# The load stage of a graph network laid out anew: finer first pieces, other places for diagonals, bound and high halves

**Profile.** One profiled execution on the slowest core, in us unless ns is written; L12 is line 12 of the kernel. 1 busy time (PEld: TensorE's weight loads), 2 busy tenths in 40 slices (PEclk: granted clock), 3 DMA queues, 4 the chain that ended last, 5 costly groups with the idle time before them and its releaser, 6 DMA issues.

```text
span 392.4 us, 4974 instructions
## 1 busy us (share of the span) xinstructions
PE 372.8 (95%) x1860; PEld 189.2 (48%) x1860; DVE 157.8 (40%) x381; ACT 151.8 (39%) x186; POOL 17.1 (4%) x28
## 2 busy tenths in 40 slices
PE   6999969787899999999999999999999999999995
PEld 6554525234445544544544444455554565555553
DVE  4779785839711113241115144045455221120212
ACT  1998949656044325423422000113324240320501
POOL 2101010000000000000000301010111000000000
PEclk9999989999999999999999999999999999999999
DMA  7975556500524456454300000000000010010101
GB/s 271 378 259 220 208 214 216 189 25 28 215 76 158 195 214 232 197 160 150 119 2 0 0 0 0 3 0 2 0 0 0 3 53 2 0 53 2 53 2 53
DMA packets 10178, 38.76 MB, mean 99 GB/s; under 512 B 944, under 2 KB 6064, under 8 KB 6064
## 3 DMA queue, kind: packets, MB, share of 16 engines
q1 hardware_dynamic: 10160, 38.51, 26.9%
HBM read 36.41 MB, written 2.10 MB: 98 GB/s over the span
## 4 chain that ended last, share of the span: by engine, by line
PE 86%; DVE 9%; issue 2%; DMA 1%; ACT 1%; POOL 0%; DVEq 0%; POOLq 0%; ACTq 0%; SPq 0%
PE acc L936 18%; PE acc L937 17%; PE acc L938 17%; PE acc L888 10%; PE acc L962 6%; PE acc L965 3%; DVE at_lo L540 3%; PE acc L976 3%; PE work L882 2%; PE work L855 1%; DMA ring<-in_adj_t 1%; PE acc L1013 1%; PE work L996 1%; PE work L1106 1%; DVE zT L569 1%
## 5 line engine op out<-in xcount | busy, mean ns | idle before, releaser
L936 PE MATMUL acc<-at_lo,z_hi 128*128 128x512 f16 (+1 forms) x256 | 97.0, 379 | 0.0
L937 PE MATMUL acc<-at_hi,z_lo 128*128 128x512 f16 (+1 forms) x256 | 97.0, 379 | 0.0
L938 PE MATMUL acc<-at_hi,z_hi 128*128 128x512 f16 (+1 forms) x256 | 97.0, 379 | 0.0
L938 PEld LDWEIGHTS acc<-at_hi,z_hi 128*128 128x128 f16 x256 | 25.1, 98 | 30.2
L936 PEld LDWEIGHTS acc<-at_lo,z_hi 128*128 128x128 f16 x256 | 25.2, 99 | 28.1 <-issue 0.7
L937 PEld LDWEIGHTS acc<-at_hi,z_lo 128*128 128x128 f16 x256 | 25.1, 98 | 27.9 <-issue 0.3
L540 DVE SCALAR_TENSOR_TENSOR at_lo<-ring,ascale,at_hi 128x2048 f16<-128x2048 f32 x16 | 37.5, 2346 | 2.0 <-ACT at_hi L321 2.0
L321 ACT ACTIVATE at_hi<-ring,ascale 128x2048 f16<-128x2048 f32 x16 | 31.9, 1991 | 4.8 <-DVE mm L593 4.8
L888 PE MATMUL acc<-ring,z_lo 128*128 128x512 f32 x64 | 30.2, 614 | 2.9 <-DMA ring<-in_adj_t 2.9
L962 PE MATMUL acc<-at_hi,z_hi 128*128 128x512 f16 x128 | 30.8, 380 | 0.0
L368 ACT ACTIVATE ring<-ring 128x2048 f32<-128x2048 f32 x16 | 30.4, 1901 | 0.5 <-DMA ring<-in_adj 0.5
(11 more groups left out here) (188 smaller groups left out, 390.5 us busy)
## 6 DMA issues: line engine op xcount, KB each, us to landing
ring<-in_adj_t SPq DMA_DIRECT2D x16, 1024.0 KB, 4.8
ring<-in_adj SPq DMA_DIRECT2D x16, 1024.0 KB, 4.8
xs<-in_x SPq DMA_DIRECT2D x3, 512.0 KB, 10.6
out<-xs SPq DMA_DIRECT2D x3, 512.0 KB, 2.9
xs<-in_x SPq DMA_DIRECT2D x2, 256.0 KB, 3.6
w7s<-in_L_gnn_W SPq DMA_DIRECT2D x1, 256.0 KB, 2.6
out<-xs SPq DMA_DIRECT2D x1, 256.0 KB, 2.2
out<-xs SPq DMA_DIRECT2D x2, 128.0 KB, 2.0
```

What stands on the lines that cost most here:

```text
L936: nc.tensor.matmul(out_, zh, b, start=first, stop=False)
L937: nc.tensor.matmul(out_, zl, a, start=False, stop=False)
L938: return nc.tensor.matmul(out_, zh, a, start=False, stop=last)
```

**Timings so far.**

| what | value |
|---|---|
| time before, median (lowest to highest) | 396.69 us (394.49 to 398.28) |
| profiled execution: its time, its span | 394.2 us, 392.4 us |
| TensorE, VectorE, ScalarE busy over the span | 372.8 us (95%), 157.8 us (40%), 151.8 us (39%) |
| the same from 0 to 100 us | 84.98, 72.87, 70.89 us |
| granted TensorE clock, 50 to 60 us (40 to 50, 60 to 70) | 0.83 (1.00, 1.00) |
| TensorE's first product of layer 1 / first f16 product of layer 2 | 10.80 us / 96.28 us |
| adj_t block, from issue to landing | 4.8 us |

**Computes.**

```python
def gcn_layer(adj, x, w):
    return relu(adj @ (x @ w))

def L1(x, adj, W):
    adj_hat = adj + eye(n)
    d = adj_hat.sum(axis=1) ** (-0.5)
    return relu((d[:, None] * adj_hat * d[None, :]) @ x @ W)

h = maximum(layernorm(x), 0.0)
z = h
for w in (W1, W2, W3, W4, W5, W6):     # 256-128-128-64-128-128-256
    z = gcn_layer(adj, z, w)
x = x + z
h = maximum(layernorm(x), 0.0)
x = x + L1(h, adj, W)
```

**Change tried.** Pieces of x: the first two blocks become a piece each (they still come in one transfer), so six pieces in place of five, and the first adj_t block is loaded before the second x transfer. TensorE starts with 8 warming products in place of 12 and does not wait for the bf16 constants. The order of `transposes` and `first_z` among the columns changes with the pieces, and so do the places of `hT_copy` on ScalarE and of `ln_stats`, `centred` and `z1_scaled` on VectorE. The weight norms are taken in bf16, with a slack of 1.02 in place of 1.01, one block later on ScalarE. The diagonals are formed ahead of low halves 4, 6 and 10 (before: 8, 8 and 11). The absolute values of the last two blocks have another place, so they wait for one group of row sums less. ScalarE writes the last two high halves before it waits for the bound; VectorE takes low half 13 before the tail, the evacuations ahead of the bound and of low halves 14 and 15; TensorE takes the last adj_t block by itself and the first small product ahead of the third bank's last columns.

```diff
@@ -33,7 +33,7 @@
 
 EXPONENT = 0x7F800000
 TINY = 1e-30
-R_SLACK = 1.01
+R_SLACK = 1.02
 TO_HALF = 2.0 ** -14
 EPS = 1e-5
 
@@ -129,7 +129,7 @@
         abs_h = [flat(t, 1, BF16) for t in (z_hi, z_lo)]
         hT = at_hi[:, :, N - IT:N].bitcast(F32)
         diag = w7s[:, :, :].bitcast(BF16)
-        absw = at_lo[:, NC - 1, 0:4 * (3 * P + Q)].bitcast(F32)[:, 0:3 * P + Q]
+        absw = at_lo[:, NC - 1, 0:3 * P + Q].bitcast(BF16)
         slot3 = ring[:, 3, :].bitcast(F16)
         again = (ring[:, 0, :], ring[:, 2, :])
         w7_halves = slot3[:, 0:4 * D].rearrange("p (s h n) -> p s h n", s=2, h=2)
@@ -144,7 +144,9 @@
         y1 = ring[:, 2, :].bitcast(F16).rearrange("p (s c f) -> p s c f", s=2, c=NC)
 
         def abs_of(c):
-            return at_lo[:, c + CG, :].bitcast(BF16) if c < NC - CG else abs_h[c % 2]
+            if c in (NC - 4, NC - 3):
+                return abs_h[c % 2]
+            return at_lo[:, c + CG if c < NC - CG else 2 * NC - 3 - c, :].bitcast(BF16)
 
         def z1_of(c):
             return z1_h[c // (NC // 2)][:, c % (NC // 2), :]
@@ -156,8 +158,8 @@
 
         last4 = [acc[:, 2 * IT:2 * IT + D], acc[:, 3 * IT:3 * IT + D], work[:, 2, 0:D], work[:, 3, 0:D]]
 
-        pieces = ((0, 2), (2, 4), (4, 8), (8, 12), (12, 16))
-        x_in = [sem(f"x_in{p}") for p in range(len(pieces))]
+        pieces = ((0, 1), (1, 2), (2, 4), (4, 8), (8, 12), (12, 16))
+        x_in = [sem(f"x_in{p}") for p in range(len(pieces) - 1)]
         row_in = [sem(f"row_in{s}") for s in range(CG)]
         w_first = sem("w_first")
         w_in = sem("w_in")
@@ -223,7 +225,7 @@
         @block.sync
         def _(sp):
             def load_x(p):
-                a, b = pieces[p]
+                a, b = (0, pieces[1][1]) if p == 0 else pieces[p + 1]
                 sp.dma_start(xs[:, a:b, :], x_v[:, a:b, :]).then_inc(x_in[p], 16)
 
             def load_columns(c):
@@ -231,8 +233,8 @@
 
             load_x(0)
             sp.dma_start(W1, w1.rearrange("(h p) n -> p h n", p=P)).then_inc(w_first, 16)
+            load_columns(0)
             load_x(1)
-            load_columns(0)
             load_columns(1)
             load_x(2)
             load_columns(2)
@@ -310,7 +312,7 @@
 
                 act.wait_ge(row_in[c % CG], 16 * (c // CG) + 16)
                 if c >= NC - 2:
-                    act.wait_ge(r_mm, 4)
+                    act.wait_ge(r_mm, 3)
                 nc.scalar.activation(abs_of(c), ring[:, c % CG, :], ACT.Abs,
                                      accum_out=rowsum[:, c:c + 1]).then_inc(abs_done, 1)
 
@@ -330,20 +332,23 @@
             hT_copy(0)
             hT_copy(1)
             column_sums(0)
-            for c in range(NC - 2):
+            for c in range(NC - 1):
                 column_sums(c + 1)
-                if c == NC - 3:
-                    tab_copy(2)
-                    column_sums(NC - 1)
+                if c == 0:
+                    hT_copy(2)
                 high_halves(c)
-                if c == 0:
+                if c == 1:
                     act.wait_ge(w_in, 16 * W_LOADS)
                     nc.scalar.activation(absw, wts[:, 2 * P:5 * P + Q], ACT.Abs).then_inc(absw_done, 1)
-                if c in (1, 5, 9):
-                    hT_copy((c + 7) // 4)
+                if c in (0, 5, 9):
+                    hT_copy({0: 3, 5: 4, 9: 5}[c])
                 if c == 8:
                     tab_copy(0)
                     tab_copy(1)
+                if c == NC - 3:
+                    tab_copy(2)
+            tab_copy(3)
+            high_halves(NC - 1)
 
             def z_bank(l, it, width):
 
@@ -374,11 +379,7 @@
                 nc.scalar.activation(zT[:, :], work[:, it, :], ACT.Relu).then_inc(mid_relu, 1)
 
             act.wait_ge(z_scale, 1)
-            high_halves(NC - 2)
-            tab_copy(3)
-            hi(1, 0, P)
-            high_halves(NC - 1)
-            for it in range(1, G):
+            for it in range(G):
                 hi(1, it, P)
             for l in range(2, 5):
                 act.wait_ge(z_scale, l)
@@ -493,7 +494,7 @@
             def ln_stats(p):
 
                 a, b = pieces[p]
-                dve.wait_ge(x_in[p], 16)
+                dve.wait_ge(x_in[max(p - 1, 0)], 16)
                 for c in range(a, b):
                     last = nc.vector.bn_stats(stat[:, c - a, :], xs[:, c, :])
                 step(last)
@@ -506,7 +507,7 @@
             def centred(p):
 
                 a, b = pieces[p]
-                if p >= 3:
+                if p >= 4:
                     dve.wait_ge(hT_mm, p - 1)
                 for c in range(a, b):
                     last = nc.vector.tensor_scalar(h_c[c // CG % 2][:, c % CG, :], xs[:, c, :], t16[:, c:c + 1], 0.0,
@@ -536,7 +537,7 @@
 
                 dve.wait_ge(a_hi, c + 1)
                 if c >= CG:
-                    dve.wait_ge(r_mm, c // CG)
+                    dve.wait_ge(r_mm, c // CG if c < NC - 2 else 5)
                 nc.vector.scalar_tensor_tensor(out=at_lo[:, c, :], in0=ring[:, c % CG, :], scalar=ascale[:, c:c + 1],
                                                in1=at_hi[:, c, :], op0=ALU.mult, op1=ALU.subtract).then_inc(a_lo, 1)
 
@@ -636,53 +637,54 @@
                     last = nc.vector.tensor_reduce(cnorm[:, l:l + 1], work[:, 2, n:n + width], AX.X, ALU.max)
                 last.then_inc(norm_read, 1)
 
-            ln_stats(0)
-            centred(0)
-            ln_stats(1)
-            centred(1)
+            for p in range(2):
+                ln_stats(p)
+                centred(p)
             z1_scaled(0)
+            ln_stats(2)
+            centred(2)
             column_scale(0)
-            ln_stats(2)
             z1_scaled(1)
             column_scale(1)
-            centred(2)
-            for c in range(NC - 3):
-                if c == 8:
+            ln_stats(3)
+            centred(3)
+            z1_scaled(2)
+            for c in range(NC - 2):
+                if c == 4:
                     diagonals(0)
+                if c == 6:
                     diagonals(1)
-                if c == 11:
+                if c == 10:
                     diagonals(2)
-                if c % 4 == 2:
-                    z1_scaled((c + 6) // 4)
+                if c == 2:
+                    weight_norms()
+                if c % 4 == 2 and c < 12:
+                    z1_scaled(c // 4 + 3)
                     if c == 6:
                         z1_maximum(0)
                 low_halves(c)
-                if c == 1:
-                    weight_norms()
                 if c in (3, 7):
-                    ln_stats((c + 9) // 4)
-                    centred((c + 9) // 4)
+                    ln_stats(c // 4 + 4)
+                    centred(c // 4 + 4)
                 column_scale(c + 2)
                 if c == 10:
                     z1_maximum(1)
-            column_scale(NC - 1)
             diagonals(3)
-            own_maxima()
             dve.wait_ge(tab_ready, 1)
             evacuate(1, 0, True)
-            bounds()
-            low_halves(NC - 3)
+            own_maxima()
             dve.wait_ge(tab_ready, 2)
             evacuate(1, 1, True)
-            lo(1, 0, P)
+            bounds()
             low_halves(NC - 2)
             dve.wait_ge(tab_ready, 3)
             evacuate(1, 2, True)
+            lo(1, 0, P)
             lo(1, 1, P)
-            low_halves(NC - 1)
-            lo(1, 2, P)
             dve.wait_ge(tab_ready, 4)
             evacuate(1, 3, True)
+            lo(1, 2, P)
+            low_halves(NC - 1)
             lo(1, 3, P)
             more_bounds()
             dve.wait_ge(z_split, 4)
@@ -860,7 +862,7 @@
                 pe.wait_ge(xm_done, p + 1)
                 if p > 0:
                     pe.wait_ge(hT_done, p)
-                if p == 4:
+                if p == 5:
                     pe.wait_ge(tab_ready, 2)
                 for c in range(a, b):
                     for h in range(2):
@@ -910,18 +912,17 @@
             def tab_rows(g):
 
                 pe.wait_ge(diag_ready, g + 1)
-                if g < 2:
-                    pe.wait_ge(hT_done, 4)
-                else:
-                    pe.wait_ge(hT_done, 5)
+                pe.wait_ge(hT_done, 5 if g < 2 else 6)
+                if g == 3:
+                    pe.wait_ge(tab_ready, 2)
                 nc.tensor.matmul(work[:, TAB_BANK[g], :], onesb[:, :], diag[:, g % 2, :], start=True,
                                  stop=True).then_inc(tab_mm, 1)
 
             def weight_norm_products():
 
                 pe.wait_ge(absw_done, 1)
-                nc.tensor.matmul(work[:, 2, 0:2 * P + Q], ones[:, :], absw[:, 0:2 * P + Q], start=True, stop=True)
-                nc.tensor.matmul(work[:, 2, 2 * P + Q:3 * P + Q], ones[0:Q, :], absw[0:Q, 2 * P + Q:3 * P + Q],
+                nc.tensor.matmul(work[:, 2, 0:2 * P + Q], onesb[:, :], absw[:, 0:2 * P + Q], start=True, stop=True)
```

(26 more changed lines are left out.)

**Predicted.** TensorE was taken to carry the order up to about 100 us, its idle time being what can be won. Terms summed to 12.3 us at most; 11.5 off 396.69 gave 385.2 us, range 380 to 390.5 us.

**Effect.** Faster: a run takes 3.0% less time than it did.

The changed kernel takes 384.38 us, the median of 4 runs (383.38 to 384.63), against 396.53 us (394.49 to 398.28) before it, now the median of 4 runs in place of 3: a ratio of 0.9697, 95% interval 0.9652 to 0.9741, so 3% faster.

The account below looks back on a forecast made before the run.

Parts of the forecast that it names:

- waits of TensorE in the load stage: Row tables, last adj_t block and evacuations: idle time and slower products, together 12.8 us; nearly all goes but some 2 us.
- the rival: Follow-up experiments, not the prediction: VectorE's low-half work sets the end; each edit alone gains 2 us or less; no chance given.
- the start: Before the first blocks: first product about 2.5 us earlier, 1.5 us lost again, bf16 norm products give 0.5 us.
- a wait of TensorE behind ScalarE: At the start: ScalarE stands for the transposes of blocks 4 to 7, so TensorE waits; 1.5 us lost.
- the sum: Load stage and start: 12.8 - 2 + 2.5 - 1.5 + 0.5 = 12.3 us at most; 11.5 taken.
- the way to the other side: At the start: half-clock first blocks, VectorE three microseconds behind, later loads follow, waits only move; 397 us; slower 0.02.
- closed stream: Rest of the program: a closed TensorE stream that moves up by the same amount as the load stage.

**Why the prediction was right in its time, and where it was wrong.**

**What was forecast and what came.** 385.2 us was forecast in a range of 380 to 390.5 us, and 384.38 us came. The kernel is faster because TensorE no longer stands behind short steps of VectorE, the diagonals and the evacuations, that were queued behind its long low halves. This cause was named: waits of TensorE in the load stage, at the row tables, at the last adj_t block and at layer 1's evacuations, 12.8 us with the slow products behind the first, of which all but 2 us would go, so 10.8. In the two traces 11.7 us went: 6.7 us at the row tables (the 3.58 us wait, the block's products of 4.62 us behind it that now take 3.60, the 1.30 us wait, and 0.8 us in the table products between them, slow before, and in small gaps), 1.1 at the last block, 3.8 at the evacuations. What is left are 1.55 us at the last block and 0.22 at an evacuation.

**The earlier diagonals and the new tail are the whole of the gain, shown by doing each alone.** The earlier diagonals alone took the kernel from a median of 397.75 us (393.82 in its one run at a mean clock of 0.996) to 389.76, the new tail alone to 388.81, both with nothing else of the change to 382.10, below the whole change. That VectorE's total of low halves sets the end whatever the order, the rival, is refuted: its work was the same in all of these.

**The step that failed is the start.** The prediction gave it a net gain of 1.5 us: 2.5 from fewer warming products and a smaller first piece of x, 0.5 from bf16 norms, 1.5 lost in a wait of TensorE behind ScalarE. These three came about as forecast: the first product began 2.67 us earlier, the norm products took 0.6 us less, and TensorE's new wait is 1.70 us. Yet the fifth block began 1.78 us later, a miss of 3.3 us. With the old start and the rest of the change the kernel took 382.10 us, so the new start costs about 2.3 us (1.4 between the runs at a mean clock of 1.000). Three things that the sum put at nothing took the gain back.

- The first product ran at a low clock in the profiled execution: 5.40 us in place of 3.67, granted clock 0.58 and 0.56 from 8 to 12 us, after a warm-up of 3.45 us (before: 5.06) and a wait of 1.09 us for the first adj_t block, which had not landed when the earlier x was ready. Forecast only as the way to the other side, this is a part of the likely case. It is not in every execution: with the same eight warming products another run has 3.70 us. The Trainium skill (TensorE: Matmul & The Clock Gate, Part 1: The HAM clock gate) says that the number of slow products at a kernel's start differs from run to run; these two rows, of two kernels with the same warming products, agree in that, though here the warming products ahead were granted 1.00 and the clock fell behind them. No run puts the twelve warming products back alone, so why the first product is slow stays open.
- About 1 us of the earlier first product was no gain. With the finer pieces of x, the first weight product of block 1 and the transposes of blocks 2 and 3, which stood ahead of the first product, now stand behind it, from 13.36 to 14.40 us.
- VectorE fell behind. ScalarE waits 3.12 us for the transposes of blocks 4 to 7, because their copy now comes ahead of the third block's absolute values. The prediction named this and priced it as a wait of TensorE alone; but taking TensorE's 1.70 us away, with the norms' absolute values moved earlier, brought the end of the stage only 0.6 us forward. VectorE's low half 2 (the third) began at 29.45 us in place of 27.19, and low halves free the slots of later loads. A part of that lateness, an estimated 1.4 us, comes through the slow first product, behind which TensorE reaches those transposes at 18.97 us, against 17.54 with the same start where that product is not slow. With ScalarE's early order put back (this copy and the norms' absolute values), and the rest of the new start kept, the kernel took 381.31 us, by runs at like mean clocks 1.4 to 2.6 us under the changed kernel.

**What made up for it is the clock before.** The sum was worked out on rows of a trace of 394.2 us and taken off a median of 396.69 us. Of thirteen runs of the kernel before on one chip seven took 396.4 to 398.0 us at a mean granted clock of 0.987, and six about 394 at 0.996. With products that are not used put into its two long waits (at the row tables and at the last adj_t blocks), all ten runs were at 0.998 or more and took 392.1 to 393.8 us. So in part of its executions the kernel before lost a further 3.2 us (the medians of the two groups, 397.6 less 394.4) to low clock behind its waits, which its profiled execution does not show. The changed kernel's trace has no wait of TensorE longer than 1.70 us from layer 1's first product to the end of the load stage, and its four runs lie within 1.25 us. From trace to trace the change is worth 9.9 us, not the 11.5 of the prediction; the medians differ by 12.15. The right time therefore rests partly on luck, on errors that cancel: 3.3 us too much credit at the start stand against 0.9 us too little at the waits, 0.8 us that were taken off the sum of 12.3, and some 2 us of clock that the sum did not contain.

**The range and the chances.** The rest of the program did move up as a closed stream: the last small product came 9.89 us earlier and the span ended 9.9 us earlier. The way to the other side, early lateness of VectorE that every later load follows, does exist, but small: against the kernel with the old start, VectorE's low half 2 began 2.2 us later (29.45 against 27.21) and its low half 11 still 1.8 us later (68.37 against 66.61).

**What to carry to other kernels.**

Order the short work that another engine waits for (a diagonal, an evacuation, a scale) ahead of the long passes that nothing awaits yet; here the two edits that do this, and take the last block's products apart, were worth 12 us of span with no work removed. Price a wait of TensorE with the slower products behind it, and look at the mean clock of all runs, not only of the profiled one. When a gain is made at the start, follow it through the engine that frees the buffers: what TensorE won alone in front was mostly gone at the last load, and two short steps put in other places on ScalarE cost more (1.4 to 2.6 us) than the new start gave with them put back (0.8 us of median, with ranges that overlap).

**What the runs showed of the hardware that was not expected.**

- The clock behind a wait of TensorE. Behind waits of 3.55, 3.58 and 3.56 us (in the kernels with the diagonals alone, before the change, and with the tail alone) the granted clock fell from 1.00 (2.4 GHz) to the lower of its two levels, 1.2 GHz (down to 0.50 to 0.58 in stretches of 2 us), and came back to 1.00 while TensorE worked on; a block's products of 3.60 us took 4.62 and 4.99 us behind the last two. In the profiled execution of the kernel before, the products behind a wait of 2.90 us took 5.39 us for twelve matmuls, the same as with that wait filled. The Trainium skill (TensorE: Matmul & The Clock Gate, HAM oscillation — how this bites in real kernels) describes waits for data that throttle the engine again; the row of 0.50 behind the 3.55 us wait for an adj_t block agrees.
- One program, two times. The kernel before ran in about 394 us or in 396.4 to 398.3 us, at mean clocks of 0.996 and 0.987, with no run between; with the same waits filled with products that are not used it did not. A profile shows one of the two.
- In two kernels with the same start, the same eight warming products were followed by a first product of 5.40 us in one execution and of 3.70 us in another, where the wait ahead of it was 1.09 and 0.73 us.
